# Spacing the steps of the norms in VectorE's queue: a gap more behind the statistics, none ahead of a pair's end, another order at the end

## What was changed

One `yield 1` more behind three statistics steps (`lno1`, `lno3`, `fin1`), so that a task spends one more pump between them and the step that uses them. No pump in the gaps with `gap % 16 == 14`, the gap in front of the last value sum of a pair. In `post`, the order o0 d0 o1 d1 o2 d2 o3 d3 (o: output projection of the last block, d: down products of the block before) becomes d0 o0 o1 d1 o2 o3 d2 d3.

```diff
@@ lno_task
             ensure(lno_tasks[n - 2])
         p.take_st(p.add("lno1", n))
         yield 1
+        yield 1
         p.add("lno2", n)
         of_give(("o", n))
         yield 1
         p.take_st(p.add("lno3", n))
+        yield 1
         yield 1
         while lnb_free(3) is None or (t4 > 0 and not lno_tasks[n - 1]["done"]):
             yield 0
@@ make_plan
     last = nblk - 1
-    post = []
-    for t in range(4):
-        post += [o(last, t, n) for n in range(2)] + d(last - 1, t)
+    d_end = [d(last - 1, t) for t in range(4)]
+    o_end = [[o(last, t, n) for n in range(2)] for t in range(4)]
+    post = (d_end[0] + o_end[0] + o_end[1] + d_end[1] + o_end[2] + o_end[3]
+            + d_end[2] + d_end[3])
     post += [tr3(last, t) for t in range(4)]
...
                 for c in phases[b].get(gap, []):
                     c[0]()
-                pump(1)
+                if gap % 16 != 14:
+                    pump(1)
```

## What the kernel has to compute

```python
x = x + layernorm(attention(layernorm(x), Wq, bq, Wk, bk, Wv, bv, Wo, bo))
x = x + layernorm(ffn(layernorm(x), w_gate, w_up, w_down))
# ffn: h = silu(x @ wg.T) * (x @ wu.T);  h @ wd.T, int weights times 1/127
# layernorm: (x - mean) / sqrt(var + 1e-5), no gain and no bias
```

## The kernel as it stood

| what | value |
|---|---|
| median of three runs | 4430.34 us (4429.7 to 4433.92) |
| profiled execution, its own time | 4431.1 us |
| its span on the slowest core | 4429.6 us (cores 4414.3 to 4429.6) |
| TensorE busy | 4138.4 us, 93% |
| ScalarE busy | 2496.1 us, 56% |
| VectorE busy | 1581.4 us, 36% |
| GpSimd busy | 328.9 us, 7% |

### One profiled run, no edit

One profiled execution on the slowest core, in us unless ns is written; L12 is line 12 of the kernel. 1 busy time (PEld: TensorE's weight loads), 2 busy tenths in 40 slices (PEclk: granted clock), 3 DMA queues, 4 the chain that ended last, 5 costly groups with the idle time before them and its releaser, 6 DMA issues.

```text
span 4429.6 us, 93853 instructions; the slowest of 8 cores (4414.3 to 4429.6 us)
## 1 busy us (share of the span) xinstructions
PE 4138.4 (93%) x34703; PEld 1994.1 (45%) x35328; DVE 1581.4 (36%) x2563; ACT 2496.1 (56%) x2881; POOL 328.9 (7%) x828
## 2 busy tenths in 40 slices
PE   6866899999999999999999999999999999999998
PEld 2333444444444444444444444444444444444444
DVE  2201333334333333433333333333434343434353
ACT  2365666565555656555565655656555666666621
POOL 1000100001010000100001010000101010101010
PEclk9988999999999999999999999999999999999999
DMA  7567874545555455554555555455554444444442
GB/s 154 125 159 171 204 202 161 176 156 191 166 166 173 151 177 170 167 172 162 166 168 180 165 178 162 151 184 154 172 164 150 150 147 150 147 150 147 140 138 100
DMA packets 296445, 716.06 MB, mean 162 GB/s; under 512 B 93568, under 2 KB 142720, under 8 KB 295552
## 3 DMA queue, kind: packets, MB, share of 16 engines
q1 hardware_dynamic: 291360, 682.21, 48.6%
q0 software_dynamic: 4640, 27.79, 4.4%
HBM read 613.43 MB, written 138.94 MB: 170 GB/s over the span
## 4 chain that ended last, share of the span: by engine, by line
PE 79%; DMA 5%; ACT 5%; issue 5%; DVE 4%; SPq 1%; POOL 1%; ACTq 0%; DVEq 0%; POOLq 0%
PE ps L899 28%; PE ps L913 12%; PE ps L936 10%; PE ps L961 10%; PE ps L861 8%; PE ps L874 4%; PE ps L888 4%; ACT e_t L1027 3%; DMA q_d<-kst 2%; DMA xin<-x 2%; ACT of_t L1018 1%; PE ps L837 1%; DMA v_d<-vst 1%; DVE bst L1037 1%; PE ps L972 1%
## 5 line engine op out<-in xcount | busy, mean ns | idle before, releaser
L1027 ACT ACTIVATE e_t<-ps 128x1024 bf16<-128x1024 f32 x2048 | 1982.7, 1022 | 1030.3 <-PE ps L936 1024.0
L899 PE MATMUL ps<-ln_t,ring 128*128 128x512 bf16 x5839 | 1395.3, 380 | 53.6 <-DVE th_t L1123 11.9
L899 PEld LDWEIGHTS ps<-ln_t,ring 128*128 128x128 bf16 x6144 | 548.1, 98 | 722.0 <-issue 167.3
L961 PEld LDWEIGHTS ps<-kv_t,e_t 128*128 128x128 bf16 x16384 | 625.3, 98 | 262.9 <-issue 87.6
L913 PE MATMUL ps<-wd_t,h_t 128*128 128x512 bf16 x2920 | 691.9, 379 | 16.6 <-issue 6.1
L961 PE MATMUL ps<-kv_t,e_t 128*128 128x65 bf16 x16384 | 672.5, 194 | 18.4 <-DVE at_t L1150 18.4
L936 PE MATMUL ps<-kv_t 64*128 64x512 bf16 x4096 | 630.3, 384 | 51.1 <-ACT e_t L1027 41.8
L1123 DVE SCALAR_TENSOR_TENSOR th_t<-th_t,ps 128x512 f32<-128x512 f32 x384 | 264.0, 687 | 845.7 <-ACT th_t L1012 845.6
L1012 ACT ACTIVATE th_t<-ps 128x512 f32<-128x512 f32 x384 | 229.4, 598 | 417.6 <-PE ps L899 400.7
L913 PEld LDWEIGHTS ps<-wd_t,h_t 128*128 128x128 bf16 x3072 | 275.5, 98 | 350.1 <-issue 66.9
L1135 DVE SCALAR_TENSOR_TENSOR h_t<-th_t,ps 128x512 bf16<-128x512 f32 x384 | 263.9, 687 | 434.4 <-PE ps L899 434.1
(11 more groups left out here) (55 smaller groups left out, 1989.6 us busy)
## 6 DMA issues: line engine op xcount, KB each, us to landing
ring<-wgu_bf SPq DMA_DIRECT2D x384, 512.0 KB, 4.4
kv_t<-v_d SPq DMA_DIRECT2D x128, 528.0 KB, 5.9
kv_t<-k_d SPq DMA_DIRECT2D x128, 512.0 KB, 4.1
xin<-x SPq DMA_DIRECT2D x64, 512.0 KB, 4.8
ring<-wo_bf SPq DMA_DIRECT2D x64, 512.0 KB, 3.8
xr<-x SPq DMA_DIRECT2D x64, 512.0 KB, 5.0
x_d<-xr SPq DMA_DIRECT2D x64, 512.0 KB, 3.3
xf<-x_d SPq DMA_DIRECT2D x64, 512.0 KB, 5.8
```

Of the source, the lines that this page charges most:

```text
L899: t = e.matmul(bank(plan.bank[item]), u[:, c0 + di * 128:c0 + di * 128 + 128], ln3_t[:, di * 512:(di + 1) * 512], start=(di == 0), stop=(d ...
L961: t = e.matmul(ps[:, o0:o0 + 65], e_t[:, e0:e0 + 128], kv_t[:, va:va + 65], start=(kt == 0 and qt == 0), stop=(kt == 15), skip_group_check ...
L1027: e.activation(e_t[:, sl * 1024:(sl + 1) * 1024], ps[:, 1024 * j:1024 * (j + 1)], AF.Exp, scale=0.125).then_inc(s_exp, 1)
```

## Measured

About level: a run takes 0.39% less time than it did.

The changed kernel takes 0.9961 of the time before, 95% interval 0.9946 to 0.9975; on the 4434 us median of before that is 17 us less, between 11 and 24. Some executions, the profiled one of after among them, had one die at a lower granted clock and are left out of the times (the others took 4412.75 to 4420.24 us), and all rows of after are those of core 7, on the die that kept its clock (0.986, as before).

A forecast was written before the change was run, and what follows sets the result against it. The prediction took TensorE to bound the kernel, with only its waits to win back. Division -13, evictions -3, new end order -1 and losses at transposes +5 summed to -12 us: 4418 us, range 4408 to 4430.

The forecast's parts named there:

- 13 of the 18.4 us of waiting for the division come back: At pair ends, TensorE's value sums wait 18.4 us for VectorE's division; 13 us of that was expected back.
- It happens where a block's norm steps fall in the gap ahead of the division: In gap 14 of 16, ahead of the division: once the first norm's second step, twice a bn_stats step.
- The last four blocks are tight and lose time, with the second block 5 us in all: Transposes: two norms forced out ahead in the first output block, last four blocks tight; 5 us lost together.
- Pumps fall by an eighth: Across the kernel, tasks grow from 5 to 7 steps while pumps fall by an eighth.
- The slower outcome: Tasks still open at every block's transposes: some 2 us in 15 blocks, about 4446 us; slower by over 0.2%: chance 0.04.
- 3 us from late evictions: Gate products wait 11.9 us for a late eviction; 3 us of that was expected back.
- The new order at the end brings about 1 us: At the kernel's end, the first product no longer waits for the last attention tile's copy: about 1 us gained.
- the 6 us ahead of the gate products stay: At the kernel's end, two lnb buffers keep the last two lnb steps between the transposes, so 6 us stay.
- 101 us of TensorE waits to win back: From 1200 to 4228 us TensorE is busy 2926.53 of 3028 us, leaving about 101 us of waits to win back.
- -12 us: Whole kernel: the forecast change in time, summed as -13 - 3 - 1 + 5 us.
- the 4418 us forecast: Whole kernel: predicted time 4418 us, range 4408 to 4430; faster by over 0.2% given 0.65.

## Review

### Why the prediction was right in size and wrong in place

A norm behind the output projection is four steps on VectorE: `lno1` and `lno3` take statistics, which GpSimd finishes, and `lno2` and `lno4` use them. One step goes into each gap between TensorE's chunks of work. At a pair's end VectorE also divides the attention sums, and TensorE's next value sums wait for that division.

The main cause of the measured gain is one collision in each of the last four attention blocks: the four steps of a norm ran in four gaps in a row just ahead of the first pair's division, two of them waited for GpSimd, and TensorE stood 2.7 to 3.1 us and in most cases then ran its next eight products at about half rate. Taking it apart, with a smaller one of 0.62 us eight score steps later, gives 5.3 to 5.7 us a block, 22.1 us in all on core 7. With the spacing and the empty gap in those four blocks alone the kernel took 0.9942 of the time before; with them in the other twelve, 1.0010. With the spacing alone the four blocks gained the same 22.1 us, with the empty gap alone 15.0 us.

Point by point:

- *13 of the 18.4 us of waiting for the division come back.* The mechanism, a norm step holding VectorE in front of the division, was right. On core 7 the wait fell from 21.4 to 2.8 us, 14 us of it in the last four blocks, so the term was a little low.
- *It happens where a block's norm steps fall in the gap ahead of the division: once the first norm's second step, twice a bn_stats step.* This is the step that failed. That count holds for the blocks with projections (4 to 11 among them), and on core 7 those show no such wait and no gain (264.5 to 265.0 us before, 264.5 to 264.8 after). The last four have fewer chunks, their gaps are shorter and the norm starts two gaps earlier, so it is `lno4`, behind `lno1` to `lno3`, that stands ahead of the division. That a total of 18.4 us had only 13 waits, up to 3.1 us long, should have led to asking when they happened.
- *The last four blocks are tight and lose time, with the second block 5 us in all.* Wrong for the four: they are where all is gained. In the second block two norms were forced out ahead of their transposes, as forecast: TensorE waited 2.14 and 8.59 us on core 7, the longer with VectorE waiting 5.91 us for an input load. Two waits for weights in that block, 11.8 us together, shrank to 4.4 us at the same time. The block's mean over the cores is 239.0 us before, 240.2 after (cores 4 to 7) and 242.5 with the change in the first twelve blocks alone, but single cores before lie between 233.9 and 243.4: a loss of a few microseconds is possible and not shown.
- *Pumps fall by an eighth.* By a sixteenth: one gap in sixteen is left empty, 8 of 128. The slower outcome, norms still open at the transposes in every block, wanted some 2 us in 15 blocks against 17 gained, which makes about 4443 us (4446 was forecast, with more where two are forced). It did not come: outside the second block TensorE waits for the `lnb` of those norms only at the kernel's end, on core 7 for 1.32 and 0.71 us, as before.
- *3 us from late evictions.* Nothing came: gate products waited 13.3 us for these before and 14.0 us after. VectorE's waits for GpSimd, 63.7 us in 59 waits on the slowest core before, cost nothing that these runs show where VectorE has slack: with the change in the first twelve blocks alone they fell, between 1200 us and the start of block 13 on core 7, from 32.3 to 19.7 us ahead of `lno2` and from 19.1 to 9.2 us ahead of `lno4`, and the kernel took 1.0010 of the time before.
- *The new order at the end brings about 1 us, and the 6 us ahead of the gate products stay.* The second half holds to the hundredth, 6.23 us in both. From the last exponential to the first gate product it is 67.8 us before on cores 0, 2 and 5 and 69.4 on 4, 6 and 7, and 66.97 after on cores 4 to 7: 0.8 or 2.4 us. Some of that is lost again behind it: on cores 4 to 7 the stretch to the very end is 204.8 to 205.4 us after and 204.9 to 207.6 before. This part was read from the traces and not run alone.
- *Not in the sum: the clock.* On core 7 the wait shown cost 1.58 us more than itself (3.47 less 1.89 us for eight products), and the four together about 6.4 us by the same reckoning (their eight products took 3.58, 3.47, 3.48 and 3.42 us). It is not always so: on cores 0, 1 and 6 the same wait in block 13, 3.0 us, was followed by 1.89 us at a granted clock of 1.00, and block 13 took 220.1 us there and 221.8 on core 7. With the empty gap alone the wait in block 14 was 1.08 us, the products took 1.89 us, and the block gained 3.7 us where the wait shrank by 1.98.
- *101 us of TensorE waits to win back.* Too many: the slowest core's trace holds 34703 products for 35328 weight loads, so 625 records are missing and count as idle. On core 7 a window of 3022 us, from 1200 us to the end of the attention, has 2961.70 us busy before, 60 us idle.

So -12 us was a sum of one term too low (the division, without its clock), one that did not come (evictions) and a loss that did not come where most of it was expected. That it came near is partly luck: the place was wrong, the errors partly offset one another, and the 4418 us forecast also started from 4430 us, 4 us below the median that the kernel before has over all its runs. The measured 17 us, with an interval from 11 to 24, holds both it and the 22 us of the four blocks. The slowest core's time cannot show these to the microsecond: the attention starts, by the core, between 204 and 215 us before and between 202 and 216 us after.

### What to carry to other kernels

Before costing a wait from its total, ask when it happens: of 18.4 us in 13 waits, 14 us were four long and four short ones in the four blocks whose gaps are spaced otherwise. In an in-order queue a short step that others wait for should not stand behind a chain of steps that itself waits for another engine, here VectorE's division behind norm steps that wait for GpSimd. One gap more between the links was enough, and keeping a slot free ahead of the division did only two thirds of it. Nearly halving VectorE's waits for GpSimd in the other blocks brought nothing that the time shows.

### What the runs showed of the hardware

A wait of about 3 us can cost more than itself. After 3.06 us without products TensorE's granted clock was 0.58 of full over the next 4.1 us, and eight 128x512 products took 3.47 us; after 1.08 us it stayed at 1.00 and they took 1.89. Over the eight cores before, 29 of the 32 waits of 2.7 to 3.1 us for the division in the last four blocks were followed by such a drop (2.8 to 3.6 us for the products, where all eight are on record); with the empty gap alone, where the waits there were 0.7 to 1.1 us, none of 32 was. The three without a drop are the first of the four on cores 0, 1 and 6; what sets them apart stays open. Core 6, timeline, and the stretch behind the wait:

```profile
3370.10 0.64 PE L961 MATMUL ps<-kv_t,e_t 128*128 128x65 bf16 x16 [3.00 <-DVE at_t L1150]
3370.58 1.89 PE L888 MATMUL ps<-ring,attn_t 128*128 128x512 bf16 x8
```

```profile
3370.20:3374.20 4.00, 4.00 (x51) 2.20 (x50) 1.12 (x2) 1.25 (x2) 0.00 (x0) 1.00 0.85 329
```

A drop was also seen before at the kernel's end on core 7, behind waits of 1.44 and 0.68 us around the last attention tile: clock 0.69 over 5.2 us, where the new order of after, with the second of these waits gone, kept 1.00. On core 5 the same two waits before left the clock at 1.00.

```profile
4224.60:4229.80 5.20, 5.19 (x17) 2.03 (x18) 0.69 (x1) 0.00 (x0) 0.00 (x0) 0.69 0.00 0
```

```profile
4213.30:4218.00 4.70, 4.70 (x25) 2.25 (x26) 0.42 (x1) 0.00 (x0) 0.00 (x0) 1.00 0.43 168
```

The Trainium skill, "TensorE: Matmul & The Clock Gate", Part 1, has two clock levels and, from start to start of a 512-column product, 426.7 ns at the lower and 215.7 ns at the upper. Weight loads between the slow products before start 0.42 to 0.43 us apart (3590.18, 3590.60, 3591.03), which agrees.

```profile
3590.18 0.15 PEld L888 LDWEIGHTS ps<-ring,attn_t 128*128 128x128 bf16 x1 [0.28 <-issue]
3590.60 0.15 PEld L888 LDWEIGHTS ps<-ring,attn_t 128*128 128x128 bf16 x1 [0.28 <-issue]
3591.03 0.15 PEld L888 LDWEIGHTS ps<-ring,attn_t 128*128 128x128 bf16 x1 [0.28 <-issue]
```
